# Pairs 2 to 7 of the q and k weights in four loads, -1/8 applied with the mask, tile 1 of x scaled and rounded by ScalarE, and a new order of the calls

**Profile.** One profiled execution on the slowest core, in us unless ns is written; L12 is line 12 of the kernel. 1 busy time (PEld: TensorE's weight loads), 2 busy tenths in 40 slices (PEclk: granted clock), 3 DMA queues, 4 the chain that ended last, 5 costly groups with the idle time before them and its releaser, 6 DMA issues.

```text
span 48.4 us, 1210 instructions; the slowest of 8 cores (47.7 to 48.4 us)
## 1 busy us (share of the span) xinstructions
PE 44.2 (91%) x382; PEld 38.7 (80%) x382; DVE 34.1 (70%) x145; ACT 30.8 (64%) x101; POOL 26.9 (55%) x42
## 2 busy tenths in 40 slices
PE   0899999999899999999999999999999999999900
PEld 0899999868459769758879899899898995899800
DVE  0052675699999998699599379999489464592620
ACT  3703453635999989799999979999396007271000
POOL 4706417000599588839329995469969984003400
PEclk9999999999999999999999999999999999999999
DMA  0495999999600000000000000000000000000011
GB/s 0 107 184 107 270 284 249 284 303 328 217 3 0 0 0 14 7 0 7 0 0 0 0 0 14 0 0 0 0 0 14 0 0 0 0 0 0 0 54 54
DMA packets 1733, 3.02 MB, mean 62 GB/s; under 512 B 192, under 2 KB 960, under 8 KB 1728
## 3 DMA queue, kind: packets, MB, share of 16 engines
q1 hardware_dynamic: 1728, 2.96, 22.7%
HBM read 2.83 MB, written 0.13 MB: 61 GB/s over the span
## 4 chain that ended last, share of the span: by engine, by line
PE 84%; DVE 7%; issue 2%; POOL 1%; DVEq 0%; POOLq 0%
PE bank L797 12%; PE bank L780 12%; PE bank L769 11%; PE bank L862 11%; PE bank L816 7%; DVE qk L514 4%; PE bank L846 4%; PE bank L840 4%; PE bank L856 4%; PE bank L746 3%; PE bank L748 2%; PE bank L747 2%; PE bank L755 2%; DVE probs L523 1%; PE bank L757 1%
## 5 line engine op out<-in xcount | busy, mean ns | idle before, releaser
L283 POOL TENSOR_TENSOR probs<-probs,inv_total 128x512 f32<-128x512 f32 (+1 forms) x16 | 13.5, 862 | 5.4 <-DVE inv_total L530 5.3
L378 ACT ACTIVATE probs<-probs,neg_max 128x256 f32<-128x256 f32 (+1 forms) x32 | 14.2, 448 | 1.8 <-DVE neg_max L523 1.6
L523 DVE CUSTOM_DVE_ANT_0 probs<-bank,mask 128x256 f32<-128x256 f32 (+1 forms) x32 | 9.8, 350 | 0.3 <-PE bank L769 0.3
L780 PE MATMUL bank<-ident,probs 128*128 128x128 f32 x48 | 7.0, 276 | 0.0
L769 PE MATMUL bank<-qk 64*128 64x256 f32 (+1 forms) x64 | 7.0, 346 | 0.1
L862 PE MATMUL bank<-ident 128*128 128x128 f32 x24 | 5.7, 428 | 1.4 <-POOL ident L250 1.4
L268 POOL TENSOR_TENSOR w_lo<-w_sb,w_hi 128x128 fp32r<-128x128 f32 (+2 forms) x4 | 3.4, 846 | 6.2 <-ACT w_hi L350 6.2
L862 PEld LDWEIGHTS bank<-ident 128*128 128x128 f32 x24 | 5.3, 332 | 1.4 <-POOL ident L250 1.4
L378 ACT ACTIVATION_READ_ACCUMULATOR probs<-probs,neg_max 128x1 f32 x32 | 6.1, 191 | 0.0
L769 PEld LDWEIGHTS bank<-qk 64*128 64x128 f32 x64 | 4.6, 186 | 1.9 <-issue 1.3
L780 PEld LDWEIGHTS bank<-ident,probs 128*128 128x128 f32 x48 | 5.5, 140 | 0.7 <-issue 0.2
(11 more groups left out here) (91 smaller groups left out, 80.5 us busy)
## 6 DMA issues: line engine op xcount, KB each, us to landing
wv_sb<-x_rows SPq DMA_DIRECT2D x2, 256.0 KB, 6.1
w_sb<-x_rows SPq DMA_DIRECT2D x1, 512.0 KB, 6.4
wo_sb<-w_out SPq DMA_DIRECT2D x1, 512.0 KB, 8.2
wf_sb<-w_ffn SPq DMA_DIRECT2D x1, 512.0 KB, 8.9
w_sb<-x_rows SPq DMA_DIRECT2D x2, 128.0 KB, 2.9
w_sb<-x_rows SPq DMA_DIRECT2D x1, 256.0 KB, 4.4
x_sb<-x_rows SPq DMA_DIRECT2D x1, 128.0 KB, 2.1
out<-y SPq DMA_DIRECT2D x2, 64.0 KB, 1.5
```

Source lines behind the costliest of these rows:

```text
L283: nc.gpsimd.tensor_tensor(p_, p_, inv_total[:, s].unsqueeze(2).to_broadcast([P, 2, keys(s)]), ALU.mult).then_inc(probs_ready, 1)
L378: nc.scalar.activation(p_, p_, ACT.Exp, bias=neg_max[:, s, h:h + 1], scale=-1.0, accum_out=total[:, s, h:h + 1]).then_inc(exp_done, 1)
L523: nc.vector.tensor_tensor_reduce(out=probs[:, s, h, 0:k], in0=ps_score[s][h], in1=mask[:, 2 * P - k:], scale=1.0, scalar=MASKED, op0=ALU.a ...
L780: last = nc.tensor.transpose(ps_T[c][:, o:o + P], probs[:, s, h, kt * P:(kt + 1) * P], ident[:])
```

**Timings so far.**

| what | value |
|---|---|
| time, median of 2 runs | 50.64 us (50.52 to 50.75) |
| time of the profiled execution | 50.59 us |
| span of the profiled core | 48.4 us (47.7 to 48.4 over the cores) |
| busy: TensorE, VectorE, ScalarE, GpSimd | 44.2, 34.1, 30.8, 26.9 us |
| TensorE clock granted | full in all slices |
| TensorE's share of the chain that ended last | 84% |

**Task.**

```python
def _L0_attn_ref(x, w_qkv, w_out):            # H, D = 16, 64; E = 128
    qkv = jnp.einsum('bse,ehd->bshd', x, w_qkv)
    q, k, v = jnp.split(qkv, 3, axis=-1)
    logits = einsum('bqhd,bkhd->bhqk', q, k) / sqrt(64)   # causal mask, softmax
    out = jnp.einsum('bhqk,bkhd->bqhd', probs, v)
    return jnp.einsum('bshd,hde->bse', out, w_out)
...
x = x + _L0_attn_ref(_layernorm(x), w_qkv, w_out)         # x is 8 x 256 x 128
x = x + _L0_ffn_ref(_layernorm(x), ...)
# ffn: layernorm, ternary w1 (512 x 128), + b1, gelu, layernorm, ternary w2 (128 x 512), + b2
```

**Change tried.** The q and k weights of pairs 2 to 7 come in four loads (pairs 2, 3, 4 to 5, 6 to 7) in place of two (2 to 3, 4 to 7), and are split piece by piece. The factor -1/8 is no longer multiplied into the q weights: the instruction that adds the mask now scales by it, and the mask has the other sign. So ScalarE rounds q and k weights of a piece in one instruction and VectorE takes the remainder with a plain subtraction. VectorE centres both tiles of x in instructions of their own; then it scales tile 0, while ScalarE scales tile 1 and later rounds its transpose. ScalarE writes the two constant columns of gT, first of all that it does, which GpSimd wrote before. The order of calls is new on all four engines that compute; it is cut in places below.

```diff
     out_tiles = out.rearrange("(q p) e -> p q e", p=P)
-    W_PIECES = ((0, 1), (1, 2), (2, 4), (4, 8))
+    W_PIECES = ((0, 1), (1, 2), (2, 3), (3, 4), (4, 6), (6, 8))
...
-                if n >= 2:
+                if z % HALF == 0:
                     size = HALF * PD
-                    sp.dma_start(wv_sb[:, (n - 2) * HALF:(n - 1) * HALF].rearrange("p n d -> p (n d)"),
-                                 x_rows[:, place:place + size]).then_inc(wv_loaded[n - 2], 16)
+                    sp.dma_start(wv_sb[:, z - HALF:z].rearrange("p n d -> p (n d)"),
+                                 x_rows[:, place:place + size]).then_inc(wv_loaded[z // HALF - 1], 16)
                     place += size
...
             nc.gpsimd.memset(mask[:], 0.0)
-            nc.gpsimd.memset(ones[:], 1.0)
-            nc.gpsimd.memset(gT[:, :, :, P:P + 1], 1.0)
-            nc.gpsimd.memset(gT[:, :, :, P + 1:], -1.0).then_inc(zeroed, 1)
+            nc.gpsimd.memset(ones[:], 1.0).then_inc(zeroed, 1)
             pool.wait_ge(zeroed, 2)
-            nc.gpsimd.affine_select(out=mask[:, P:], in_=mask[:, P:], compare_op=ALU.is_ge, fill=MASKED,
+            nc.gpsimd.affine_select(out=mask[:, P:], in_=mask[:, P:], compare_op=ALU.is_ge, fill=-MASKED,
                                     base=0, pattern=[[-1, P]], channel_multiplier=1).then_inc(consts, 1)
...
                 a, z = W_PIECES[n]
-                pool.wait_ge(qk_w_hi, 2 * n + 2)
+                pool.wait_ge(qk_w_hi, n + 1)
                 nc.gpsimd.tensor_tensor(w_lo[:, a:z, 1], w_sb[:, a:z, 1], w_hi[:, a:z, 1].bitcast(F32),
                                         ALU.subtract).then_inc(k_w_lo, 1)
...
@@ -315,9 +315,11 @@
             k_low(1)
             k_low(2)
             k_low(3)
+            k_low(4)
             normalise(0)
+            normalise(1)
+            k_low(5)
             v_low(1)
-            normalise(1)
             normalise(2)
             normalise(3)
             normalise(4)
...
-            def w_high(n, c):
+            act.wait_ge(zeroed, 1)
+            for n, scale in enumerate((-2.0, 2.0)):
+                nc.scalar.activation(gT[:, :, :, P + n], neg_half[:, 0:1].unsqueeze(2).to_broadcast([P, QT, HC]), ACT.Copy,
+                                     scale=scale)
+
+            def w_high(n):
 
                 a, z = W_PIECES[n]
                 act.wait_ge(w_loaded[n], 16)
-                nc.scalar.activation(w_hi[:, a:z, c], w_sb[:, a:z, c], ACT.Copy,
-                                     scale=(-(D ** -0.5), 1.0)[c]).then_inc(qk_w_hi, 1)
+                nc.scalar.copy(w_hi[:, a:z, 0:2], w_sb[:, a:z, 0:2]).then_inc(qk_w_hi, 1)
+
+            def normalise_last():
+
+                act.wait_ge(x_centred, QT)
+                act.wait_ge(ln1_pow, 1)
+                nc.scalar.activation(xn[:, 1], x_c[:, 1], ACT.Copy, scale=rstd[:, 1:2]).then_inc(x_normed[1], 1)
+
+            def xT_high_last():
+
+                act.wait_ge(xT_made, QT)
+                nc.scalar.copy(xT_hi[:, P:], ps_xT[1]).then_inc(xT_half[1], 1)
...
 
-            w_high(0, 0)
-            w_high(0, 1)
-            w_high(1, 0)
-            w_high(1, 1)
-            w_high(2, 0)
-            w_high(2, 1)
+            normalise_last()
+            w_high(0)
+            w_high(1)
+            xT_high_last()
+            w_high(2)
             q_first()
+            w_high(3)
             v_high(0)
-            w_high(3, 0)
+            w_high(4)
             exponential(0, 0)
-            w_high(3, 1)
             exponential(0, 1)
+            w_high(5)
+            exponential(1, 0)
+            exponential(1, 1)
+            probsT_copy(0)
             v_high(1)
-            exponential(1, 0)
-            weight_sum(0)
-            exponential(1, 1)
-            weight_sum(1)
             exponential(2, 0)
             exponential(2, 1)
-            probsT_copy(0)
+            weight_sum(0)
             exponential(3, 0)
             exponential(3, 1)
+            probsT_copy(1)
+            weight_sum(1)
             exponential(4, 0)
             exponential(4, 1)
-            probsT_copy(1)
-            probsT_copy(2)
             exponential(5, 0)
             exponential(5, 1)
             exponential(6, 0)
             exponential(6, 1)
             exponential(7, 0)
             probsT_copy(3)
+            probsT_copy(2)
...
@@ -443,10 +460,10 @@
             exponential(10, 1)
             exponential(11, 0)
             exponential(11, 1)
+            probsT_copy(6)
             exponential(12, 0)
+            probsT_copy(7)
             exponential(12, 1)
-            probsT_copy(6)
-            probsT_copy(7)
             exponential(13, 0)
...
             def q_low(n):
 
                 a, z = W_PIECES[n]
-                dve.wait_ge(qk_w_hi, 2 * n + 1)
-                nc.vector.scalar_tensor_tensor(out=w_lo[:, a:z, 0], in0=w_sb[:, a:z, 0], scalar=-(D ** -0.5),
-                                               in1=w_hi[:, a:z, 0].bitcast(F32), op0=ALU.mult,
-                                               op1=ALU.subtract).then_inc(q_w_lo, 1)
-
+                dve.wait_ge(qk_w_hi, n + 1)
+                nc.vector.tensor_tensor(w_lo[:, a:z, 0], w_sb[:, a:z, 0], w_hi[:, a:z, 0].bitcast(F32),
+                                        ALU.subtract).then_inc(q_w_lo, 1)
+
+            for j in range(QT):
+                nc.vector.tensor_scalar(x_c[:, j], x_sb[:, j], mv[:, j, 0:1], None, ALU.subtract).then_inc(x_centred, 1)
             dve.wait_ge(ln1_pow, 1)
-            for j in range(QT):
-                nc.vector.tensor_scalar(xn[:, j], x_sb[:, j], mv[:, j, 0:1], rstd[:, j:j + 1],
-                                        ALU.subtract, ALU.mult).then_inc(x_normed, 1)
-            def xT_high(j):
-
-                dve.wait_ge(xT_made, j + 1)
-                nc.vector.tensor_copy(xT_hi[:, j * P:(j + 1) * P], ps_xT[j]).then_inc(xT_half, 1)
+            dve.wait_ge(x_centred, 1)
+            nc.vector.tensor_scalar(xn[:, 0], x_c[:, 0], rstd[:, 0:1], None, ALU.mult).then_inc(x_normed[0], 1)
+            def xT_high_first():
+
+                dve.wait_ge(xT_made, 1)
+                nc.vector.tensor_copy(xT_hi[:, 0:P], ps_xT[0]).then_inc(xT_half[0], 1)
 
             def xT_low(j):
 
-                dve.wait_ge(xT_half, j + 1)
+                dve.wait_ge(xT_half[j], 1)
                 nc.vector.tensor_tensor(xT_lo[:, j * P:(j + 1) * P], ps_xT[j], xT_hi[:, j * P:(j + 1) * P].bitcast(F32),
                                         ALU.subtract).then_inc(xT_ready, 1)
...
                     nc.vector.tensor_tensor_reduce(out=probs[:, s, h, 0:k], in0=ps_score[s][h],
-                                                   in1=mask[:, 2 * P - k:], scale=1.0, scalar=MASKED,
+                                                   in1=mask[:, 2 * P - k:], scale=-(D ** -0.5), scalar=MASKED,
                                                    op0=ALU.add, op1=ALU.min,
                                                    accum_out=neg_max[:, s, h:h + 1]).then_inc(scores_masked, 1)
...
             q_low(0)
-            xT_high(0)
-            xT_high(1)
+            xT_high_first()
             xT_low(0)
             xT_low(1)
             q_low(1)
             q_low(2)
             k_first()
+            q_low(3)
             qk_copy(1)
+            v_low(0)
             qk_copy(2)
-            v_low(0)
             mask_and_max(0)
+            q_low(4)
             qk_copy(3)
-            q_low(3)
+            invert(0)
             mask_and_max(1)
-            invert(0)
             v_copy(0)
+            q_low(5)
+            invert(1)
             v_copy(1)
             mask_and_max(2)
             qk_copy(4)
             qk_copy(5)
-            invert(1)
             mask_and_max(3)
+            qk_copy(6)
             invert(2)
+            qk_copy(7)
+            invert(3)
             mask_and_max(4)
-            qk_copy(6)
-            invert(3)
-            qk_copy(7)
             mask_and_max(5)
+            mask_and_max(6)
+            mask_and_max(7)
             invert(4)
-            mask_and_max(6)
+            v_copy(3)
+            v_copy(2)
...
             mask_and_max(8)
-            v_copy(2)
             mask_and_max(9)
-            invert(6)
             mask_and_max(10)
-            v_copy(3)
+            mask_and_max(11)
+            mask_and_max(12)
+            weight_means()
             invert(7)
+            weight_scales()
             invert(8)
+            mask_and_max(13)
+            mask_and_max(14)
             invert(9)
-            mask_and_max(11)
+            mask_and_max(15)
             out_copies(0, 4)
+            ternary_minus(0)
+            ternary_minus(1)
+            weight_gains()
             invert(10)
-            mask_and_max(12)
-            mask_and_max(13)
+            ternary_plus(1)
             invert(11)
-            mask_and_max(14)
-            weight_means()
             invert(12)
-            mask_and_max(15)
```

(111 more changed lines are left out.)

**Forecast.** TensorE was taken to bound the kernel almost from end to end. One group of scores fewer (-0.2 us), early idle time (-0.15) and new waits (+0.1) summed to -0.25 us: 50.64 to 50.4 us, range 49.7 to 51.0 us.

**Effect.** The edit saved 1.0% of the run time.

The kernel after took 50.13 us (median of 11 runs, 50.05 to 50.27), the kernel before 50.63 us beside it: a ratio of 0.990 (95% interval 0.987 to 0.992), 0.50 us less. In some runs the cores of one die or both had a lower granted clock, for reasons outside the kernel; the times, ratios and stage lengths here are those of the other runs and cores.

The account below looks back on a forecast made before the run.

Parts of the forecast that it names:

- TensorE's own list: TensorE's queue of products, said to bound the kernel almost from end to end; the change keeps the same products.
- The start was worth nothing: Up to the first projection: TensorE's identity products set it, not x's normalisation, so splitting tile 1 gives 0.0 us.
- Early idle time, -0.15 us: TensorE's idle time between 7.37 and 12.54 us, 0.16 us, may go too: -0.15 us.
- One group of scores fewer, -0.2 us: Scores 4 to 7 and 8 to 15 put together, four groups where there were five: -0.2 us.
- New waits, +0.1 us: VectorE and ScalarE have little slack; masks 2 and 3 come behind copies and remainders: +0.1 us allowed.
- The strongest way to the other side: ScalarE ends exponentials of steps 0 to 7 about 0.8 us later, TensorE waits for last transposes: about 51.3 us.
- The constants moved to ScalarE, 0.0 us: Moving the constants to ScalarE shortens nothing TensorE waits for, as its list sets the first projection: 0.0 us.

**Why the prediction was right, and where its terms were off.**

The prediction said 50.4 us, a gain of 0.25 us, with TensorE's own list as the limit. Measured were 50.13 us, a gain of 0.50 us (ratio 0.990, interval 0.987 to 0.992). The sign and the place were right; the gain came out at twice its size. The terms behind the sum were further off than the sum, in both directions.

**The main cause** is the new order of the calls, which takes two waits out of TensorE's way. The attention runs in 16 steps, numbered from 0. Take the stretch from TensorE's first scores to its first product of v with the probabilities of step 4 (the fifth weighting): 19.86 us before, 19.22 us after, mean of the cores. With all of the change but the order both waits stayed, and the kernel took 51.11 us in its one run. The finer loads and pieces are needed to keep the gain. With the order alone the kernel was slower than before (ratio 1.008, interval 1.004 to 1.012): one block of scores took 1.99 us in place of 1.06 us, all others were as long as in the kernel after. VectorE had to take the remainder of four pairs' q weights there, ahead of a copy for which TensorE waits, and was held up by GpSimd's own remainder (1.14 to 1.79 us in place of 0.68 us on seven cores). With the order and the four loads, and nothing else of the change, the stretch took 19.21 us.

**The start was worth nothing: right.** It was said that TensorE's identity products, and not the layernorm, set the first projection. It starts at 6.85 us before and 6.87 us after (mean of the cores), and at 6.75 us with x normalised by VectorE alone; single cores of one kernel lie further apart than that (6.44 to 7.05 us before). One thing behind it was left out: on one core of the kernel before the first scores came 3.14 us after the first projection and not 2.4 to 2.6 us. TensorE's weight loads stood still for 0.76 us there, for a copy that came behind the remainder of pairs 2 and 3.

**Early idle time, -0.15 us: too small.** It was read from TensorE's busy time up to 12.54 us (5.01 of 5.17 us). The record of the product before the wait runs to 12.38 us and that of the next starts at 12.54 us, so only 0.16 us show as idle. The weight loads show more: 0.58 us without one, while VectorE copied q and k of pair 3. The two groups of products of x with the v weights around it took 1.91 us, where two such groups take 1.50 us in the kernel after. So about 0.41 us were lost.

**The wait for a mask: not in the sum.** The scores of step 8 waited for VectorE's mask of step 5 (0.45 us without a weight load, about 0.39 us lost), and two other steps lost 0.06 us. Busy time up to 46.02 us had shown 0.20 us of idle time in all. These waits are gone too.

**One group of scores fewer, -0.2 us: right, as far as rows show.** The scores of steps 4 to 15 took 1.12 + 1.11 + 0.07 + 1.16 + 1.09 = 4.55 us before and 1.93 + 1.98 = 3.91 us after. Of these 0.64 us about 0.45 us were waits, and 0.2 us are left for the group. It had stood between weightings and transposes, so with it went one change of the kind of product. A product of another kind put into the middle of the scores, two changes more, cost 0.39 us.

**An output product moved forward: not in the sum.** The kernel after does the first output product ahead of the fifth weighting, for 0.39 us. The kernel before does it later, but the next stretch, up to the ninth weighting (v with the probabilities of step 8), became no shorter for that (5.58 us before, 5.57 us after). Why is open. With it the terms of the first stretch add up to -0.41 - 0.45 - 0.2 + 0.39 = -0.67 us; measured were -0.64 us.

**New waits, +0.1 us: too small, and at another place.** They were put at VectorE's masks of steps 2 and 3. The lead of 0.73 us at the fifth weighting fell to 0.36 us at the first feed-forward product. There VectorE made the last ternary weights directly ahead of it, at the moment when GpSimd began its own sum of weights, and took 1.27 us in place of 0.74 us. With that one call moved ahead the product came 0.36 us earlier, and the ratio was 0.986 (0.983 to 0.990).

So it was luck that the terms from the first scores to the first feed-forward product came out as they did: -0.25 us were forecast and 0.27 us are gone (29.56 to 29.29 us), while -0.15 us had stood for 0.86 us of waits, and +0.1 us for 0.39 us and 0.36 us. The rest of the 0.50 us is not divided: the first scores came 0.09 us earlier in the two profiled executions, while over all runs the mean span of a core fell from 48.17 to 47.65 us.

**The strongest way to the other side**, exponentials 0.8 us late and a wait at the last transposes, did not come: the exponentials of step 7 ended 0.1 us later than before, and TensorE reached the products behind the last transposes with its lead of 0.73 us whole.

**The constants moved to ScalarE, 0.0 us: right only within the spans.** With them back on GpSimd, and x back on VectorE as well, the kernel took 49.72 us (ratio 0.982). The part of the time outside the recorded spans was 1.7 to 1.8 us there and 2.0 to 2.2 us in the kernel after. With x alone put back it stayed at 2.0 to 2.2 us, with the constants alone it fell to 1.7 to 1.8 us. What this part consists of stays open.

**What to carry to other kernels.**

Read the waits of a saturated engine from its weight loads and from the lengths of equal blocks of work, not from its busy share, and count the changes of the kind of product, not the groups. An order of calls and the size of the pieces are one decision: the order that won 0.64 us in the attention part lost time with pieces twice as large. When a stage comes earlier, look at which operations of VectorE and GpSimd now start together behind it.

**What the runs showed of the hardware.**

A large operation of VectorE with two inputs in SBUF and one of GpSimd that reads SBUF do not run side by side: in the pairs looked at here the later one ended its whole time alone, less 0.13 to 0.20 us, after the end of the first. Measured were 1.27 us in place of 0.74 us and up to 1.79 us in place of 0.68 us on VectorE, and 1.16 us in place of 0.73 us on GpSimd. This agrees with what the Trainium skill, "SBUF — State Buffer", SBUF: two separate sides, states: the shared port pair is an exclusive lock, and whichever starts first keeps it. At near ties the recorded starts need care. With VectorE on record 0.024 us or more ahead, GpSimd paid; with a lead of 0.023 us or less, or none, VectorE paid, for the last ternary weights on every core at the full clock where the two met. On that hung 0.36 us of the kernel.

A block of scores (64*128) between products of 128*128 has about 0.19 us of its own, whatever its length, and cutting one in two cost 0.39 us.

The time outside the recorded spans depends on the kernel: 2.0 to 2.2 us in seven kernels and 1.7 to 1.8 us in three, the same in every run of each. The kernel before had 2.02 to 2.19 us on three chips.
